# Layer 1 attention: its opening in lent PSUM banks with weights by group, additions shared at its end, the feed-forward's weights and tokens fetched there

## The diff under test

In the attention, the weight block and the first one and a half ticks become a written-out prologue. It loads and splits the weights of one group of heads at a time (the other three groups after, in tiles of the later sums), puts projections in turn into three banks (`ps_prep`, `ps_y`, one of `ps_sc`), turns into a fourth, and maxima alternately into two banks of `ps_sc` and the two of `ps_max`. Units are taken group by group, with batches inside. In the last unit VectorE makes the sums of heads 2 and 3 and GpSimd those of 0 and 1. In the last two ticks the gate, up and output weights are fetched and converted piece by piece, and the feed-forward's first token tiles are loaded. The feed-forward loses its weight block; it fetches the down weights in four pieces in its first tick, and its tokens lie as four tiles, so that a matmul reads four runs of 128 columns.

```diff
+        prep_banks = [ps_prep[:, :, :], ps_y[:, :].rearrange("p (a n) -> p a n", n=P), ps_sc[:, 3, :].rearrange("p (a n) -> p a n", n=P)]
+        turn_bank = ps_sc[:, 2, :].rearrange("p (a n) -> p a n", n=P)
...
+        def early_bank(m, c):
+
+            return prep_banks[(CPB * m + c + 1) % 3]
+
+        def early_pair(i):
+
+            return ps_sc[:, 0:PAIR, :] if i <= LAST_QB0 and i % 2 == 0 else ps_max[:, :, :]
+
+        sched = (1, 2, NT, NT + 1)
...
+                pe.wait_ge(made, CONSTANTS)
+                pe.wait_ge(w_lo_made, KD)
+                early_project(0, 0)
+                early_project(0, 1)
+                early_project(0, 2)
+                early_turn(0, 0)
+                early_project(0, 3)
+                early_project(0, 4)
+                early_turn(0, 1)
+                early_project(0, 5)
+                maxima_of(0, 2)
+                early_project(0, 6)
+                maxima_of(2, 4)
+                early_turn(0, 2)
+                early_project(0, 7)
+                maxima_of(4, 7)
+                early_turn(0, 3)
+                maxima_of(7, 8)
+                early_project(1, 0)
+                maxima_of(8, 11)
+                early_project(1, 1)
+                maxima_of(11, 14)
+                early_turn(1, 0)
+                maxima_of(14, 15)
+                early_project(1, 2)
+                maxima_of(15, 18)
+                early_project(1, 3)
+                maxima_of(18, 21)
+                need(pe, lo_ready, TURNS + 1)
+                turn_max(0, 0, turn_bank)
+                maxima_of(21, 26)
+                need(pe, proj_read, CPB + 4)
...
+            def late_add(qb, kt):
+
+                m, hs = NT - 1, slice(PAIR, HPG)
+                total = summed[qb][kt // PER_SUM]
...
+                dve.tensor_tensor(total[:, hs, :], old[:, hs, :], probs[kt % RING][:, hs, :], ALU.add).then_inc(added_late, 1)
+
+            def ffn_piece(n):
+
+                dve.wait_ge(raw_ld[n % 2], 16 * (n // 2 + 1))
...
+                    dve.tensor_scalar(ffn_matrix(n), ffn_raw[n % 2][:, :], ZERO_POINT, None, ALU.subtract).then_inc(ffn_made, 1)
...
+            def load_ahead():
+                need(sp, proj_done, CPB * NT)
+                for c in range(CHUNKS // CPB):
+                    sp.dma_start(fp32(x_tiles[:, c, :, :, :]).rearrange("p h k n -> p (h k n)"), xt_in[c]).then_inc(x_ahead, 16)
...
-        with ExitStack() as prep:
...
-                sp.dma_start(raw_o[:, :, :], w_rows(woT)).then_inc(wo_in, 16)
-                sp.dma_start(raw_gate[:, :, :], w_rows(gateT)).then_inc(gate_in, 16)
-                sp.dma_start(raw_up[:, :, :], w_rows(upT)).then_inc(up_in, 16)
-                sp.dma_start(raw_down[:, :, :], w_rows(downT)).then_inc(down_in, 16)
-                load_xt(sp, 0)
...
-                        mm = pe.matmul(out_bank[:, :], w[:, k, P * j:P * j + P], xt[:, half, k, :], start=(k == half == 0), stop=(k == KD - 1 and half == 1))
+                        mm = pe.matmul(out_bank[:, :].rearrange("p (c n) -> p c n", n=P), w[:, k, P * j:P * j + P], x_tiles[:, :, half, k, :], start=(k == half == 0), stop=(k == KD - 1 and half == 1))
...
                     if j == 0:
-                        need(pe, xt_ld, 16 * CB * (t + 1))
+                        need(pe, xt_ld, 16 * CB * t)
```

More of the change, by code:

```diff
@@ L1059, in store, with prologue @@
                                  tile[qb][:, :].rearrange("p (c n) -> p c n", n=P)).then_inc(y_den_stored[qb], 16)
+            def prologue():
+                w_in = wqkvT.rearrange("(k p) g n -> p k g n", p=P)
+                sp.dma_start(raw(0)[:, 0, :], w_in[:, 0, 0, :]).then_inc(raw_in[0], 16)
+                load(0, 0)
+                for k in range(1, KD):
+                    sp.dma_start(raw(0)[:, k, :], w_in[:, k, 0, :]).then_inc(raw_in[k], 16)
+                for c in range(1, CPB):
+                    load(0, c)
+                for g in range(1, GROUPS):
+                    sp.dma_start(raw(g), w_in[:, :, g, :]).then_inc(later_in[g - 1], 16)
+                    load(1, g - 1)
+                load(1, 3)
@@ L1065, in tick @@
-                load(t, 2)
-                load(t, 3)
+                if not early:
+                    load(t, 1)
+                    load(t, 2)
+                    load(t, 3)
+                if late and t == NT:
+                    load_raw(0)
+                    load_raw(1)
+                    load_ahead()
+                if late and t == NT + 1:
+                    load_raw(6)
+                    load_raw(7)
                 store(t - 2, 0, den_read, den_sb, den_out)
+                if late and t == NT + 1:
+                    load_raw(8)
+                    load_raw(9)
@@ L1073, in tick @@
                 store(t - 2, 1, den_read, den_sb, den_out)
+                if late and t == NT:
+                    for n in range(2, 6):
+                        load_raw(n)
+            prologue()
             ticks(sp, *sched, tick)
@@ new lines, in turned, with max_copied, split @@
+            def turned(m, i, b, bank):
+                need(act, qk_turned, TURNS * m + i + 1)
+                act.activation(qk_hi[b][:, :, 2 * P * i:2 * P * i + 2 * P], bank.rearrange("p (a c) n -> p a (c n)", a=2), ACT.Copy).then_inc(hi_ready, 1)
+            def max_copied(m, i, bank):
+                need(act, max_turned, QB * m + i + 1)
+                act.activation(max_t[i][:, :], bank.rearrange("p a n -> p (a n)"), ACT.Copy).then_inc(max_t_ready, 1)
+            def split(g):
+                act.wait_ge(later_in[g - 1], 16)
+                for k in (0, 2):
+                    act.activation(w_hi[:, k:k + 2, g, :], raw(g)[:, k:k + 2, :], ACT.Copy).then_inc(w_hi_made, 1)
@@ new lines, in prologue @@
+            def prologue():
+                act.dma_start(cos_t[:, :, :], rope_cos.rearrange("(c p) f -> p c f", p=P)).then_inc(tabs_in, 16)
+                act.dma_start(sin_t[:, :, :], rope_sin.rearrange("(c p) f -> p c f", p=P)).then_inc(tabs_in, 16)
+                for k in range(KD):
+                    act.wait_ge(raw_in[k], 16)
+                    act.activation(w_hi[:, k, 0, :], raw(0)[:, k, :], ACT.Copy).then_inc(w_hi_made, 1)
+                for i in range(TURNS - 1):
+                    for c in ((0, 1, 2), (3, 4), (5, 6))[i]:
+                        projected(0, c, 0, early_bank(0, c))
+                    turned(0, i, 0, turn_bank)
+                projected(0, 7, 0, early_bank(0, 7))
+                turned(0, 3, 0, turn_bank)
+                projected(1, 0, 1, early_bank(1, 0))
+                split(1)
+                projected(1, 1, 1, early_bank(1, 1))
+                turned(1, 0, 1, turn_bank)
+                split(2)
+                projected(1, 2, 1, early_bank(1, 2))
+                split(3)
+                projected(1, 3, 1, early_bank(1, 3))
+                max_copied(0, 0, turn_bank)
@@ L1080, in tick @@
             def tick(t, p):
-                for s in range(STEPS):
+                for s in steps_of(t):
                     m, qb, kt = quad(t, s)
@@ L1133, in tick @@
                         n = quad_index(m, qb, kt)
-                        for i in range(HPG // PAIR):
+                        for i in range(1 if shared(m) else HPG // PAIR):
                             hs = slice(PAIR * i, PAIR * i + PAIR)
@@ L1176, in maximum, with prologue, maxima_of, early_rope @@
                     dve.tensor_reduce(minus_max[:, js, 0:P:HD], maxima[b][:, js, :, :], AX.X, ALU.max, negate=True).then_inc(max_ready, 1)
+            def prologue():
+                def maxima_of(first, end):
+                    for i in range(first, end):
+                        maximum(0, 0, i, early_pair(i))
+                def early_rope(m, c):
+                    need(dve, rope_step, 4 * (CPB * m + c))
+                    rope(m, c, early_bank(m, c))
+                for k in range(KD):
+                    dve.wait_ge(w_hi_made, k + 1)
+                    dve.tensor_tensor(w_lo[:, k, 0, :], raw(0)[:, k, :], fp32(w_hi[:, k, 0, :]), ALU.subtract).then_inc(w_lo_made, 1)
+                dve.wait_ge(tabs_in, 32)
+                early_rope(0, 0)
+                early_rope(0, 1)
+                early_rope(0, 2)
+                low(0, 0, 0, turn_bank)
+                early_rope(0, 3)
+                early_rope(0, 4)
+                low(0, 0, 1, turn_bank)
+                early_rope(0, 5)
+                maxima_of(0, 2)
+                early_rope(0, 6)
+                maxima_of(2, 4)
+                low(0, 0, 2, turn_bank)
+                early_rope(0, 7)
+                maxima_of(4, 7)
+                low(0, 0, 3, turn_bank)
+                maxima_of(7, 8)
+                early_rope(1, 0)
+                maxima_of(8, 11)
+                early_rope(1, 1)
+                maxima_of(11, 14)
+                low(1, 1, 0, turn_bank)
+                maxima_of(14, 15)
+                early_rope(1, 2)
+                maxima_of(15, 18)
```

(33 more changed lines are left out.)

312 lines of the change are left out of this document (180 added, 132 removed).

## The program it belongs to

```python
    x = x + s * g
    xn = _layernorm(x, axis=-1)
    s = _L1_attn_ref(xn, wq, wk, wv, wo)
    g = _silu(_L1_ffn_ref(xn, wq_gate, s_gate, wq_up, s_up, wq_down, s_down))
    x = x + s * g

# attention: 16 heads of 32 channels
    q, k, v = (proj(wq), proj(wk), proj(wv))
    q, k = apply_rope(q, k, sin, cos)
    att = softmax(einsum('bhqd,bhkd->bhqk', q, k) / sqrt(32))
    y = einsum('bhqk,bhkd->bhqd', att, v)
    return y @ wo.T

# feed-forward: 1408 hidden channels, W = (int32 weight - 128) * scale
    gate = silu(_qlinear(x, wq_gate, s_gate))
    up = _qlinear(x, wq_up, s_up)
    return _qlinear(gate * up, wq_down, s_down)
```

## The kernel as it stood

| | before |
|---|---|
| median of 3 runs | 3121.56 us (3112.64 to 3123.32) |
| profiled execution, its own time | 3116.13 us |
| profiled execution, span | 3114.0 us |
| TensorE matmul busy | 2878.6 us (92%) |
| VectorE busy | 1842.0 us (59%) |
| ScalarE busy | 1298.4 us (42%) |
| GpSimd busy | 1425.2 us (46%) |

### Profiler output for the unedited kernel

How to read it: one execution, slowest core, us unless ns; L and a number is a source line. 1 busy time by engine, 2 the same in 40 slices (tenths; PEclk the granted TensorE clock), 3 DMA queues, 4 the chain that set the end, 5 groups by cost and what they waited for, 6 DMA issues and landing times. The chain is left out here.

```text
span 3114.0 us, 54321 instructions
## 1 busy us (share of the span) xinstructions
PE 2878.6 (92%) x19392; PEld 2017.0 (65%) x19392; DVE 1842.0 (59%) x2701; ACT 1298.4 (42%) x2015; POOL 1425.2 (46%) x1006
## 2 busy tenths in 40 slices
PE   6999999699999994799999999999999669999999
PEld 5878878588888873455555555555554248788887
DVE  5657676577777653566666666666666144444444
ACT  3211111366666651255555555555555522222222
POOL 2014555122333320177777777777777812222222
PEclk9999999899999997699999999999999979999999
DMA  3211121122222323122222222222221052322221
GB/s 122 89 54 61 54 67 41 34 85 81 96 86 85 101 78 133 41 69 69 69 69 69 69 68 75 83 72 70 77 72 32 25 192 88 95 95 81 88 88 47
DMA packets 151494, 238.98 MB, mean 77 GB/s; under 512 B 13232, under 2 KB 78896, under 8 KB 151344
## 3 DMA queue, kind: packets, MB, share of 16 engines
q1 hardware_dynamic: 149904, 235.45, 22.9%
q10 hardware_dynamic: 1440, 1.33, 0.1%
HBM read 178.02 MB, written 58.72 MB: 76 GB/s over the span
## 5 line engine op out<-in xcount | busy, mean ns | idle before, releaser
L1170 DVE TENSOR_REDUCE l_attn_maxima<-l_attn_ps_max 128x2 f32<-128x1024 f32 x512 | 626.9, 1224 | 247.9 <-PE l_attn_ps_max L1222 235.6
L1143 POOL TENSOR_TENSOR l_attn_summed<-l_attn_summed,l_attn_probs 128x1024 f32<-128x1024 f32 x256 | 601.4, 2384 | 56.6 <-ACT l_attn_probs L1094 56.6
L1094 ACT ACTIVATE l_attn_probs<-l_attn_ps_sc 128x1024 f32<-128x1024 f32 x512 | 497.6, 1028 | 124.4 <-PE l_attn_ps_sc L1210 123.8
L1143 POOL TENSOR_TENSOR l_attn_summed<-l_attn_probs 128x1024 f32<-128x1024 f32 x128 | 302.8, 2391 | 334.0 <-ACT l_attn_probs L1094 334.0
L62 PE MATMUL l_attn_ps_prep<-l_attn_wqkv_hi,l_attn_xt 128*128 (+1 forms) x1024 | 286.1, 362 | 37.8 <-DMA l_attn_xt<-xt_chunks 21.3
L1423 POOL TENSOR_TENSOR l_ffn_ht_lo<-l_ffn_mixed,l_ffn_ht_hi 128x512 fp32r<-128x512 f32 x88 | 114.0, 1295 | 451.5 <-ACT l_ffn_ht_hi L1444 451.5
L1222 PEld LDWEIGHTS l_attn_ps_max<-l_attn_qk_hi 32*128 32x128 f32 x1024 | 97.2, 185 | 305.3 <-DVE l_attn_maxima L1170 294.1
L1222 PE MATMUL l_attn_ps_max<-l_attn_qk_hi 32*128 32x512 f32 x1024 | 240.0, 463 | 48.5 <-DVE l_attn_maxima L1170 25.4
L1232 PE MATMUL l_attn_ps_y<-l_attn_probs,l_attn_v 128*32 128x512 f32 x2048 | 273.4, 606 | 1.1 <-ACT l_attn_probs L1094 1.1
L1101 ACT ACTIVATE l_attn_x_tok<-l_attn_ps_prep 128x256 f32<-128x256 f32 x128 | 49.2, 385 | 445.9 <-DVE l_attn_ps_prep L1159 445.9
L62 PEld LDWEIGHTS l_attn_ps_prep<-l_attn_wqkv_hi,l_attn_xt 128*128 128x128 f32 x1024 | 185.7, 196 | 74.4 <-issue 32.1
(11 more groups left out here) (231 smaller groups left out, 6212.1 us busy)
## 6 DMA issues: line engine op xcount, KB each, us to landing
l_attn_xt<-xt_chunks SPq DMA_DIRECT2D x128, 512.0 KB, 3.6
xt_chunks<-l_ffn_xt SPq DMA_DIRECT2D x32, 512.0 KB, 4.6
l_ffn_xt<-xt_chunks SPq DMA_DIRECT2D x32, 512.0 KB, 5.9
l_attn_xin<-in_x SPq DMA_DIRECT2D x32, 256.0 KB, 4.3
l_attn_piece<-in_w_fcT SPq DMA_DIRECT2D x16, 512.0 KB, 4.2
s<-l_attn_s_sb SPq DMA_DIRECT2D x32, 256.0 KB, 2.2
l_attn_piece<-in_w_projT SPq DMA_DIRECT2D x16, 512.0 KB, 3.9
l_ffn_xa<-in_x SPq DMA_DIRECT2D x32, 256.0 KB, 2.7
```

The lines of the kernel that those rows point to most:

```text
L1094: act.activation(probs[kt % RING][:, hs, :], ps_sc[:, hs, :], ACT.Exp, scale=ATT_SCALE).then_inc(exp_done, 1)
L1143: pool.tensor_tensor(total[:, hs, :], old[:, hs, :], probs[kt % RING][:, hs, :], ALU.add).then_inc(added, 1)
L1170: dve.tensor_reduce(maxima[b][:, j, PAIR * hp:PAIR * hp + PAIR, half:half + 1], ps_max[:, :, :], AX.X, ALU.max).then_inc(max_read, 1)
```

## Measured

| | before | after |
|---|---|---|
| median (lowest to highest), 4 runs each | 3118.3 us (3112.64 to 3123.32) | 3031.62 us (3030.74 to 3035.55) |
| profiled execution, its own time | 3116.13 us | 3032.01 us |
| profiled execution, span | 3114.0 us | 3030.3 us |
| TensorE matmul busy | 2878.6 us (92%) | 2858.4 us (94%) |
| VectorE busy | 1842.0 us (59%) | 1869.5 us (62%) |

The account below looks back on a forecast made before the run. Where the change acts, two seams and no engine were taken as the limit. From 3121.6 us, 32 came off for the opening (8 and 24) and 39 for the end (32, 5 and 2), giving 3050 us, range 3035 to 3066.

Parts of the forecast that it names:

- First projection 8 us earlier, since a quarter of the weights is enough: Opening of the attention: the first projection needs only a quarter of the weights split, estimated at 8 us less.
- I put the first scores 73 us after the first projection in place of 97.1: Opening, behind the first projection: either engine's work, 50 to 64 us, sets the pace, with waits; 24 us saved.
- Of 37.15 us some 5 remain, 32 less: TensorE's idle time before the feed-forward's first matmul: weights and tokens are ready, so store, engines' wait and start remain.
- Shared additions end with the last exponential, 5 us less: End of the attention: denominators waited 6.17 us for GpSimd; additions shared with VectorE would end with the last exponential.
- the converted pieces and late additions fall where VectorE has no maxima left: End of the attention: claimed that this added work falls where VectorE has no maxima left; no size of its own.
- A warmer clock should halve the first group's 3.64 us: Start of the feed-forward: a warmer clock halves the time of the first group, 2 us less.
- The steady loops are unchanged: Steady loops outside the two seams: claimed to be unchanged, with no term in the sum.
- The way to the other side: Feed-forward's 1408 gate and up matmuls: four separated runs might add 0.07 us each, 99 us in all, giving 3149 us.

## Afterwards

### Why the prediction was right about the seams and too slow by 18 us

The main cause of the outcome is that two seams of the attention in layer 1, in which no engine was the limit, became shorter: the opening, from the first weight transfer to the first scores, from 113.9 to 73.9 us, and the end, from the last product with v to the feed-forward's first matmul, from 47.7 to 12.1 us. These are 75.6 of the 83.7 us between the two profiled spans. Runs confirm both: with the lent banks alone taken away the kernel took 3075.0 us (ratio to before 0.9848, 0.9832 to 0.9865), with the fetch of the feed-forward's weights alone put back behind the attention 3061.7 us (0.9812, 0.9795 to 0.9828), and with the whole change 3031.6 (0.9725, 0.9704 to 0.9746). The prediction was 3050 us with a range of 3035 to 3066; the sum forecast a gain of 71 us, and the measured one is 86.7 us in medians. Two terms failed most: the stretch from the first projection to the first scores, put at 24 us less, where 31.1 came, and the loops of the feed-forward, put at nothing, where 4.9 came. Point by point:

**First projection 8 us earlier, since a quarter of the weights is enough: right in size, two thirds right in its reason.** It came 7.82 us after the first weight transfer instead of 16.74, 8.9 us less. The weights were fetched and split 5.6 us sooner. The other 3.3 us were not foreseen: the old kernel's first projection waited last for the tokens, whose load was issued at 1198.14, behind the end of all splits, and the new kernel issues it at 1182.63, beside them.

**"I put the first scores 73 us after the first projection in place of 97.1": the mechanism was right, the term was too small.** It took 66.1 us, 31.1 less and not 24. It counted the busy time of the old stretch as fixed work and put waits on top. But the busy time isn't fixed: 220 records of TensorE took 50.2 us in the new kernel, 59.0 with own banks for the maxima, and 69.1 without any lent bank, at granted clocks of 0.73, 0.70 and 0.63. A bank that lets TensorE go on thus pays twice, once for the wait and once for the clock. The Trainium skill, "TensorE: Matmul & The Clock Gate", section "What's actually happening", says that the clock is set by how busy TensorE has been. The stretches agree with it only loosely: 76% busy at 0.73, 70% at 0.70 and 64% at 0.63 fit, but the old kernel was 64% busy at 0.71, and the new opening in another execution 73% busy at 0.83. In the new kernel the first six projections and two turns fill 16.3 us without a gap, at 0.83. The banks are needed for it: without lent banks the same order takes 108.2 us, 11 more than the old code. Whether they would bring as much in the old order was not run. Some us of the stretch are no property of the code, as the same opening took 62.1, 65.9, 66.1 and 68.0 us in four kernels that share it, at clocks of 0.83 and three times 0.73; the shortest and the longest are both further below 97.1 than the 24 us forecast.

**Of 37.15 us some 5 remain, 32 less: right.** The idle time ahead of the first gate matmul is 3.36 us, and from the last denominators to that matmul 33.5 us less pass. Putting back the fetch alone cost 30 us.

**Shared additions end with the last exponential, 5 us less: wrong.** Denominators come 2.2 us sooner after the last product, and the steps are 0.9 us shorter: 3.0 us. The last exponential ended at 2431.35 and the last addition at 2436.36, 5.0 us behind it. The step that failed is "the converted pieces and late additions fall where VectorE has no maxima left". VectorE has no maxima left there, but with the pieces it was busy for 10.76 of the last 11 us (5.21 without), the time in which GpSimd held it up included, so its additions came late; and its work and GpSimd's slow each other. Without the pieces GpSimd's additions of 128x1024 took 2.35 us and those of VectorE 2.57 us, and the denominators came 2.69 us after the last product; with them 3.38 us for an addition of GpSimd, up to 3.40 for one of VectorE, and 5.09 us. The Trainium skill, "SBUF — State Buffer", section "Who interferes with whom", says that a VectorE instruction with two inputs in SBUF contends with one of GpSimd that reads SBUF, that one in a two-port mode contends with GpSimd too, and that whichever comes first holds the shared ports for its whole length while the other waits. The traces agree: an addition that took VectorE 1.22 us while GpSimd was idle took 2.57 when it began beside one of GpSimd and ended 1.1 us after it, and a conversion of 1408 columns took 0.84 to 0.89 us alone and 3.07 beside one. How much of the delay is this and how much is the later start of VectorE's additions was not separated. With all additions on GpSimd, and the pieces kept, the denominators came 12.8 us after the last product. So beside the pieces sharing saves 7.8 us there and 1.5 in the steps, some 9 us; against the old kernel, which had neither pieces nor sharing, 3.0 remain.

**"A warmer clock should halve the first group's 3.64 us", 2 us less: wrong.** The first eight gate matmuls took 3.75 us and the next eight 2.63 us. TensorE had been idle for 4.03 us ahead of the denominators, which took 3.64 us, and for 3.36 us behind them; the granted clock from the denominators to the first gate matmul was 0.50, the lower of its two levels (1.2 of 2.4 GHz). With the fetch put back TensorE had been idle for only 1.63 us ahead of the denominators, and they took 1.92 us at the full clock. The seam became short, but its gaps did not go.

**"The steady loops are unchanged": wrong, by 5 us.** In the feed-forward eight gate or up matmuls took 1.81 us from group to group in place of 1.86, and there are 176 groups: 0.05 us for each would be some 9 us. The cause is where the token tile lies in SBUF. The old kernel with this tile moved from byte 102656 of a partition to 16512, and the gate and up weights left where they were, had the faster pace in its one run, and its feed-forward took 585.0 us instead of 591.7. In the changed kernel 4.9 us of it are left. Of the rest, the first two groups take 0.7 us more (6.02 and not 5.34), partly at the low clock, and TensorE is once idle for 1.43 us in the first tick, ahead of the product with the output weights, for a reason that the trace does not show; some 2 us are open.

**Not forecast:** the part of the program that the change doesn't touch was 2.3 us shorter in the profile of the new kernel. It lay between 1181.7 and 1187.0 us in eight profiles, so this says nothing of the change.

**The way to the other side did not come:** four separated runs of 128 columns were to cost 0.07 us per matmul and bring 3149 us. With the tokens laid as one run of 512 columns in the same place, the kernel took 3031.9 us against 3031.6, so the separated runs cost nothing that these times can show.

The terms of the prediction, with what was measured: 8 (8.9), 24 (31.1), 32 (33.5), 5 (3.0), 2 (0, as the group took 3.75 us and not 3.64), and loops 0 (4.9). Against the 71 us of their sum the spans show 12.7 more: 8.0 from the opening, 4.9 from the feed-forward, 2.3 ahead of all of it and 1.5 from the fetch, less 4.0 for the additions and the first group. Another 3.0 us lie between the difference of the medians (86.7) and that of the spans (83.7), and 3.3 between the time before that I started from (3121.6) and that of all its runs (3118.3).

### What to carry to other kernels

Where no engine is the limit, look for the buffer that everything takes turns in: lending idle PSUM banks to a prologue brought 42 us, while the order of the same instructions, without them, brought less than nothing. When you size such a term, allow for TensorE's busy time itself to shrink at a higher clock once gaps close; here it went from 69.1 to 50.2 us. Before work is put where an engine "has time", look at what the neighbour does there: VectorE's conversions beside GpSimd's additions took back 4.1 us of the 33.2 us of idle time that the early fetch removes (36.60 to 3.36). And look at which wait ends last: the first projection waited for a token load behind the weights, and moving that load brought 3.3 us.

### What the runs showed of the hardware that was not expected

- The pace of matmuls with 512 moving columns depends on where the moving tile lies in SBUF: 1.864 us per eight with the tile at byte 102656 of a partition, 1.813 at 16512 and at 82048. Which property of the address counts is open; only three places were tried.
- Four runs of 128 columns, 4 KB apart, are read as fast as one of 512.
- The same opening, instruction for instruction, took 62.1 us at a granted clock of 0.83 and 65.9, 66.1 and 68.0 us at 0.73, in four profiled executions, not all on one chip. With its spread of 5.9 us this stretch with gaps varies by more than four executions of the whole kernel do (3030.7 to 3035.6 us).
